# Weight tiles of a fused attention and MX feed-forward kernel: two moved to a later stage, their transposes and copies re-ordered, and the first FP4 block started in the drain

### Which function is being tuned?

```python
x = x + tanh(g_xattn[0]) * L0_xattn(layernorm(x), ctx, ctx)
x = x + tanh(g_ffn[0])   * L0_ffn(layernorm(x), gate_w, up_w, down_w)
x = x + tanh(g_xattn[1]) * L1_xattn(layernorm(x), ctx, decay, W_in, ...)
x = x + tanh(g_ffn[1])   * L1_ffn(layernorm(x), gate_up_packed, ..., down_scales)

# L0_xattn: softmax(q^T k / sqrt(512), axis=1) applied to v, for each batch
# L0_ffn:   _mx(h) @ _mx(down_w).T,  h = silu(_mx(x) @ _mx(gate_w).T) * (_mx(x) @ _mx(up_w).T)
# _mx:      per 32 values: s = max(max|t| / 448, 1e-30); float8_e4m3(t / s) * s
# L1_xattn: y = Z + mean over the sequence of a decayed scan; layernorm(y) * gamma + beta
# L1_ffn:   FP4 weights times group scales; silu(gate) * up, down, divided by its rms
```

### What does the change do?

The attention makes 22 weight tiles; tiles 22 and 23 are made in MX units 0 and 2, and the 24 others follow from unit 4. In a tick with two tiles, the second one's transposes move from between the halves of the output product to behind both, and its two copies move to the next tick. SyncE issues the loads of the context ahead of the store of a batch and the load of x. In the units after the last MX unit, the gate, up and silu work of FP4 block 0 of the first group is issued between the hidden parts of the last MX units, and taken out of the FP4 loop; weight block 8 is unpacked there too, its scales being loaded before SyncE waits for the last MX stores.

```diff
 CHUNK_TILES = 12
 FP8_MAX = 448.0
 SCALE_MIN = 1e-30
+LATE_TILES = 2
 ROUNDER_GAIN = 2.0 ** 20 - 1.0
 ROUNDER_MIN = 1.5 * 2.0 ** 14
 HIHI_HILO_LOHI = ((0, 0), (0, 1), (1, 0))
...
-    NW = 2 * CHUNK_TILES
+    NW = 2 * CHUNK_TILES - LATE_TILES
...
-        return (3 * t + 1) // 2
+        return (NW * t + B // 2) // B
...
+            if 1 <= t - 1 < B:
+                load_ct(t - 1)
             if 0 <= t - 3 < B:
                 store_x(t - 3)
             if t == B - 1:
                 yield
+            if 2 <= t + 2 < B:
+                load_c(t + 2)
             if 3 <= t + 2 < B:
                 load_x(t + 2)
-            if 1 <= t - 1 < B:
-                load_ct(t - 1)
-            if 2 <= t + 2 < B:
-                load_c(t + 2)
...
+            if at_tick(t - 2, 1) is not None:
+                w_high(at_tick(t - 2, 1))
             for k in (0, 1):
                 if at_tick(t, k) is not None:
                     w_absolute(at_tick(t, k), k)
...
-            if at_tick(t - 1, 1) is not None:
-                w_high(at_tick(t - 1, 1))
...
+            if at_tick(t - 2, 1) is not None:
+                w_low(at_tick(t - 2, 1))
             for k in (0, 1):
                 if at_tick(t, k) is not None:
                     w_round(at_tick(t, k), k)
...
-            if at_tick(t - 1, 1) is not None:
-                w_low(at_tick(t - 1, 1))
...
-            if at_tick(t - 1, 1) is not None:
-                turn_w(at_tick(t - 1, 1))
             if t == B + 1:
...
                 out(o, range(DB // 2, DB))
+            if at_tick(t - 1, 1) is not None:
+                turn_w(at_tick(t - 1, 1))
             if t == B:
...
-        w_base = {i: (i - FIRST_W) * W_SPAN // 2 // (LAST_W - FIRST_W) * 2 for i in range(FIRST_W, LAST_W)}
+        PAIR_W = 2 * CHUNK_TILES
+        w_base = {i: (i - FIRST_W) * 2 if i < PAIR_W else 4 + (i - PAIR_W) * (W_SPAN - 4) // 2 // (LAST_W - PAIR_W) * 2
+                  for i in range(FIRST_W, LAST_W)}
...
-            all_stored(sp)
             fp4_rest()
...
+                if u == 1:
+                    pe.wait_ge(w_hi, LATE_TILES)
+                    pe.wait_ge(w_lo, LATE_TILES)
...
+                if u > NU + 1:
+                    fp4_early(u)
                 if 0 <= u - 3 < NU:
                     turn_h(u - 3)
+                if u == NU + 1:
+                    fp4_early(u)
                 if 0 <= u - 4 < NU:
                     down(u - 4)
                 if u % 2 and 0 <= (u + 1) // 2 < NT:
                     turn_x((u + 1) // 2)
                 if w_at(u, 2) is not None:
                     turn_w(w_at(u, 2))
-                fp4_early(u)
+                if u <= NU:
+                    fp4_early(u)
                 if 0 <= u < NU:
                     gate_up(u)
             fp4_rest()
...
+                if i == PAIR_W:
                     attended["summary_kept"](act)
                     attended["x_stored_of"](act, LAST_B)
-                act.activation(weight_place(Ws[1], i)[0], pX[:].rearrange("p (k i) -> p k i", i=P), ACT.Copy).then_inc(w_hi, 1)
+                act.activation(weight_place(Ws[i // PAIR_W], i)[0], pX[:].rearrange("p (k i) -> p k i", i=P), ACT.Copy).then_inc(w_hi, 1)
...
+                if u > NU:
+                    fp4_early(u)
                 if 0 <= u - 3 < NU:
                     h_high(u - 3)
...
-                hi, lo = weight_place(Ws[1], i)
+                hi, lo = weight_place(Ws[i // PAIR_W], i)
                 dve.wait_ge(w_hi, i - FIRST_W + 1)
                 dve.tensor_tensor(lo, pX[:].rearrange("p (k i) -> p k i", i=P), hi.bitcast(F32), ALU.subtract).then_inc(w_lo, 1)
...
+                if NU < u <= NU + 2:
+                    add_y(visit_ending[u - 5])
+                if u > NU:
+                    fp4_early(u)
                 if 0 <= u - 3 < NU:
                     h_low(u - 3)
                 if 0 <= u - 1 < NU:
...
-                if u - 5 in visit_ending:
+                if u - 5 in visit_ending and not NU < u <= NU + 2:
                     add_y(visit_ending[u - 5])
...
-                fp4_early(u)
+                if u <= NU:
+                    fp4_early(u)
...
+    def unless_drained(body, b):
+
+        def stage(n, slot):
+            if b or not (isinstance(n, int) and n == 0):
+                body(n, slot, b)
+        return stage
...
+            if u == drain:
+                for i in range(AHEAD * BCH, (AHEAD + 1) * BCH):
+                    load_scales(i)
+                load_words(AHEAD + 1)
+
         def rest():
-            load(1, 1)
-            load_summary(1)
-            for b in range(AHEAD, FB):
+            for b in range(AHEAD + 1, FB):
                 for i in range(b * BCH, (b + 1) * BCH):
                     load_scales(i)
-                    if i == b * BCH and b + 1 < FB:
-                        load_words(b + 1)
+                if b + 1 < FB:
+                    load_words(b + 1)
+                if b == AHEAD + 1:
+                    all_stored(sp)
+                    load(1, 1)
+                    load_summary(1)
...
+            if u == drain + 1:
+                gate_group(0, 0, 0, 1)
+            if u == drain + 2:
+                gate_group(0, 0, 0, 2)
+                gate_group(0, 0, 0, 3)
+            if u == drain + 3:
+                for i in range(AHEAD * BCH, (AHEAD + 1) * BCH):
+                    weights(i)
+                product(0, 0, 0)
...
             for b in range(FB):
-                stages.append(last_block(product, b))
-                stages.append((1, lambda n, slot, b=b: gate_group(n, slot, b, 1)))
-                stages.append((1, lambda n, slot, b=b: gate_group(n, slot, b, 2)))
+                lag, of_last = last_block(product, b)
+                stages.append((lag, of_last if b != 1 else unless_drained(product, 0)))
+                stages.append((1, unless_drained(lambda n, slot, b: gate_group(n, slot, b, 1), b)))
+                stages.append((1, unless_drained(lambda n, slot, b: gate_group(n, slot, b, 2), b)))
                 stages.append(last_block(h_part, b))
-                stages.append((1, lambda n, slot, b=b: gate_group(n, slot, b, 3)))
+                stages.append((1, unless_drained(lambda n, slot, b: gate_group(n, slot, b, 3), b)))
                 if b == 1:
                     stages.append((2, add_y))
-                stages.append((1, first_group(weights, b + AHEAD)))
+                if b:
+                    stages.append((1, first_group(weights, b + AHEAD)))
                 if b in between:
                     stages.append((0, between[b]))
...
+            if u == drain + 1:
+                first_scaled(0, 0, 0)
+            if u == drain + 2:
+                silu(0, 0, 0)
 
...
             for b in range(FB):
-                stages.append((1, lambda n, slot, b=b: first_scaled(n, slot, b)))
+                stages.append((1, unless_drained(first_scaled, b)))
+                if b == 1:
+                    stages.append((1, first_group(w_hi, AHEAD)))
                 stages.append(last_block(h_part, b))
-                stages.append((1, lambda n, slot, b=b: silu(n, slot, b)))
+                stages.append((1, unless_drained(silu, b)))
                 if b == 0:
                     stages.append((2, squares_of))
-                stages.append((1, first_group(w_hi, b + AHEAD)))
+                if b:
+                    stages.append((1, first_group(w_hi, b + AHEAD)))
...
+            if u == drain + 1:
+                gate(0, 0, 0, (0, 1))
+            if u == drain + 2:
+                gate(0, 0, 0, (2, 3))
+            if u == drain + 3:
+                up(0, 0, 0)
```

More of the change, by code:

```diff
@@ L767, in mx_and_fp4 @@
     NS = 512 // BLOCK
-    FIRST_W, LAST_W = 2 * CHUNK_TILES, 4 * CHUNK_TILES
+    FIRST_W, LAST_W = 2 * CHUNK_TILES - LATE_TILES, 4 * CHUNK_TILES
     NL = 2
@@ L838, in sums_free @@
             eng.wait_ge(y_added, NV)
-        fp4 = fp4_ffn(nc, io, shared, m, place, overlay, c0_free, c2_free, all_down, first_group_stored, all_stored, banks_free, sums_free, out)
+        fp4 = fp4_ffn(nc, io, shared, m, place, overlay, c0_free, c2_free, all_down, first_group_stored, all_stored, banks_free, sums_free, NU, out)
         block = ctx.enter_context(nc.Block())
@@ L1020, in gate_up @@
                     seen.add(c)
-                    pe.wait_ge(w_hi, (c - 1) * CHUNK_TILES)
-                    pe.wait_ge(w_lo, (c - 1) * CHUNK_TILES)
+                    pe.wait_ge(w_hi, (c - 1) * CHUNK_TILES + LATE_TILES)
+                    pe.wait_ge(w_lo, (c - 1) * CHUNK_TILES + LATE_TILES)
                 if u >= 2:
@@ L1124, in w_high @@
                 act.wait_ge(w_turned, i - FIRST_W + 1)
-                if i == FIRST_W:
+                if i == PAIR_W:
                     attended["summary_kept"](act)
                     attended["x_stored_of"](act, LAST_B)
```

(10 more changed lines are left out.)

### What does the profiler show before the change?

The page is one execution under the profiler, slowest core; times in us unless marked ns, Lnnn a source line. Parts: engine busy times, 40 slices in busy tenths (PEclk is TensorE's granted clock), DMA queues, the critical chain, the costliest instruction groups (busy, mean ns, idle before and its releaser), DMA issues.

```text
span 2153.3 us, 27276 instructions
## 1 busy us (share of the span) xinstructions
PE 2059.8 (96%) x9270; PEld 1661.7 (77%) x9270; DVE 1563.2 (73%) x2891; ACT 710.5 (33%) x1247; POOL 751.9 (35%) x807
## 2 busy tenths in 40 slices
PE   6888889999999999999999999997999999999997
PEld 4666668888888888888888888876888888878886
DVE  7888768878888887665666855666786776867854
ACT  6777623333333332221231121222323223223232
POOL 7778535544544554332342422332010110110100
PEclk9999999999999999999999999999999999999999
DMA  4544322222222222233333112332011011010000
GB/s 152 186 162 152 122 74 80 78 83 84 79 78 80 83 79 79 93 123 122 117 98 98 64 54 69 114 115 88 1 50 40 11 50 40 11 50 15 26 20 20
DMA packets 96846, 168.91 MB, mean 78 GB/s; under 512 B 9267, under 2 KB 21683, under 8 KB 96708
## 3 DMA queue, kind: packets, MB, share of 16 engines
q1 hardware_dynamic: 96708, 167.14, 23.2%
HBM read 112.54 MB, written 54.56 MB: 78 GB/s over the span
## 4 chain that ended last, share of the span: by engine, by line
PE 85%; DVE 2%; ACT 1%; issue 0%; DMA 0%; SPq 0%; POOL 0%; POOLq 0%; DVEq 0%; ACTq 0%
PE pUp L113 30%; PE pY L113 22%; PE pGate L113 16%; PE pGate L1820 5%; PE pHT L113 3%; PE pHT L989 3%; PE pXT L1820 2%; PE pXT L989 1%; PE pOut L113 1%; PE pXT L1872 0%; DMA fp_scales_bc<-in_fp_scales 0%; PE pScores L113 0%; DVE x3T_lo L1603 0%; DMA x_quantised<-x_after_attention 0%; ACT x3T_hi L1754 0%
## 5 line engine op out<-in xcount | busy, mean ns | idle before, releaser
L884 POOL TENSOR_TENSOR h_quantised<-h_quantised,h_rounders 128x512 f32<-128x512 f32 x128 | 151.8, 1186 | 535.5 <-DVE h_quantised L878 535.5
L1196 DVE TENSOR_TENSOR pUp<-h_quantised,pUp 128x512 f32<-128x512 f32 x128 | 88.6, 692 | 236.7 <-ACT h_quantised L1081 236.5
L113 PE MATMUL pY<-mx_w_hi,hT_hi 128*128 128x512 f32 x512 | 213.2, 416 | 3.2 <-DVE x_quantised L1226 3.2
L113 PE MATMUL pGate<-mx_w_hi,xT_hi 128*128 128x512 f32 x512 | 208.4, 407 | 4.1 <-DVE x_quantised L878 2.9
L113 PE MATMUL pGate<-mx_w_hi,xT_lo 128*128 128x512 f32 x512 | 203.3, 397 | 0.0
L113 PE MATMUL pGate<-mx_w_lo,xT_hi 128*128 128x512 f32 x512 | 203.2, 397 | 0.0
L113 PE MATMUL pUp<-mx_w_hi,xT_lo 128*128 128x512 f32 x512 | 202.3, 395 | 0.0
L113 PE MATMUL pY<-mx_w_hi,hT_lo 128*128 128x512 f32 x512 | 202.3, 395 | 0.0
L113 PE MATMUL pUp<-mx_w_hi,xT_hi 128*128 128x512 f32 x512 | 202.2, 395 | 0.0
L113 PE MATMUL pUp<-mx_w_lo,xT_hi 128*128 128x512 f32 x512 | 202.2, 395 | 0.0
L113 PE MATMUL pY<-mx_w_lo,hT_hi 128*128 128x512 f32 x512 | 202.0, 395 | 0.0
(11 more groups left out here) (216 smaller groups left out, 5057.1 us busy)
## 6 DMA issues: line engine op xcount, KB each, us to landing
w_tiles<-in_w_tiles SPq DMA_DIRECT2D x48, 256.0 KB, 3.1
xT_hi<-x_quantisedT_hi SPq DMA_DIRECT2D x48, 256.0 KB, 2.9
xT_lo<-x_quantisedT_lo SPq DMA_DIRECT2D x48, 256.0 KB, 3.7
x_quantised<-x_after_half_ffn SPq DMA_DIRECT2D x48, 256.0 KB, 2.6
x_tiles<-in_x SPq DMA_DIRECT2D x16, 512.0 KB, 3.8
ctx_tiles<-in_ctx SPq DMA_DIRECT2D x16, 512.0 KB, 5.8
ctx_transposed<-in_ctxT SPq DMA_DIRECT2D x16, 512.0 KB, 4.9
x_after_attention<-x_tiles SPq DMA_DIRECT2D x16, 512.0 KB, 3.0
```

Source lines behind the costliest of these rows:

```text
L113: mm = pe.matmul(out, stationary[a], moving[b], start=first and n == 0, stop=last and n == 2)
L884: pool.tensor_tensor(V_, V_, A_, ALU.subtract).then_inc(sub, 1)
L1196: dve.tensor_tensor(values, V[:, u % 2], values, ALU.mult).then_inc(h_ready, 1)
```

### How fast was the old version?

| what | value |
|---|---|
| time, median of 3 runs | 2155.02 us (2154.29 to 2158.73) |
| profiled execution: time, span | 2155.07 us, 2153.3 us |
| TensorE (PE) busy | 2059.8 us, 96% |
| VectorE (DVE) busy | 1563.2 us, 73% |
| ScalarE (ACT) busy | 710.5 us, 33% |
| GpSimd (POOL) busy | 751.9 us, 35% |
| chain that ended last, by engine | PE 85%, DVE 2%, ACT 1% |

### What was expected?

With TensorE's wait for the weight bank nearly gone, VectorE was taken to bound the attention ticks. Savings of 24 + 4 + 10 - 2 = 36 us led from 2155 to about 2119 us, between 2103 and 2137 us.

### Faster or slower?

Change in run time: -1.7%.

The changed kernel took 2120.05 us, the median of 4 runs (2115.10 to 2122.84), against 2156.81 us for the kernel before beside it (2154.29 to 2158.73, 4 runs): a ratio of 0.9828, 95% interval 0.9805 to 0.9851, so it is faster by 1.7%. The forecast was 2119 us, between 2103 and 2137 us. The profiled execution took 2122.84 us, the slowest of the four, with a span of 2121.1 us.

What follows compares the result with a forecast made beforehand.

Steps and rivals of the forecast that it cites:

- The wait for the weight bank goes: Attention ticks: TensorE's 29.7 us in 8 waits for VectorE to empty the one weight bank should nearly go, low clock too.
- VectorE then bounds the ticks, 167 us busy and about 15 us of hand-overs, 182 us in place of 206: Attention from 46.48 to 252.72 us: VectorE's work plus hand-overs to ScalarE give 182 us, 24 us saved.
- Two tiles fewer take some 5 us off VectorE: Attention ticks: at five passes of 0.67 us per tile, one and a half tiles fewer cut VectorE from 172 to 167 us.
- Another 4 us in the first ticks: First attention ticks: 4 us more saved, beyond the 24 us.
- The late tiles cost 2 us in the MX units: MX units: two tiles moved there, where TensorE is busy 48.31 of 48.40 us, were charged 2 us.
- The drain gives 10 us: Drain of the MX stage: scales loaded before the last stores and first FP4 block in its gaps give 10 us.
- The feared way: Attention and MX units: TensorE waits as long at both transposes, MX units stall 5 us; near 2160 us, slower chance 0.03.

### Why was the prediction right, and which terms were off?

The change gained 36.8 us (2156.81 to 2120.05 us), and the main cause is that the second weight tile of a tick no longer makes TensorE wait in the middle of its products: with the second tile's transposes and copies alone put back at their old places the kernel took 2134.47 us, 14.4 us more. The second cause is the drain of the MX stage: with that part alone put back it took 2133.73 us, 13.7 us more. The forecast of 2119 us, 36 us less, had both, in about the right sizes. That the sum came within 1 us is partly luck: 4 us in the first ticks did not come, 3.7 us at the end of the attention were not in the sum, and the drain gave more than was forecast.

- **The wait for the weight bank goes.** Right: TensorE's waits for it fell from 29.7 us in 8 waits to 3.4 us in 7. Part of it came back as waits before the output products (12.7 us, 4.1 before), so that between the third and the last scores TensorE waited 12.4 us less in all. It was also busy 8.7 us less there (177.5 to 168.9 us, with slightly fewer instructions), with a granted clock of 0.98 in place of 0.93: the forecast had the low clock go with the wait.
- **VectorE then bounds the ticks, 167 us busy and about 15 us of hand-overs, 182 us in place of 206.** Right in mechanism and size: from the third to the last scores VectorE was busy 168.2 of 184.8 us, so 21.3 us were gained where 24 were forecast. The 15 us of hand-overs to ScalarE were 16.6 us of idle time, of which waits for ScalarE are 11.9. That VectorE is the bound was shown by giving it more to do: its statistics passes done twice (21.8 us more work in all) made the kernel 19.1 us slower, and its idle time in the ticks stayed at 17 us. TensorE was busy 168.9 us in the same stretch, as long as VectorE, but nearly all of its 16 us of idle time there are waits for VectorE, while VectorE's 13.7 us of waits for TensorE are gone.
- **Two tiles fewer take some 5 us off VectorE.** Off. VectorE was busy 3.6 us less in the ticks, and with all 24 tiles in the attention and everything else as changed the kernel took 2121.80 us, 1.8 us more, within the scatter. Against that kernel VectorE saved the instructions of one tile in the ticks, but another pass became longer: the bf16 maximum of the rounding, 0.28 us at best, took 0.50 us in the mean and up to 1.36 us. Where the order was the old one, fewer tiles seem to have paid more: the kernel with the old places, 22 tiles and the new drain gained 21.5 us, of which the drain is about 13.7, which leaves about 8 us for the two tiles and SyncE's order together; the traces, from the first to the last scores, give 4.8 us for the same (239.3 to 234.5) and 2.3 us in the new order (219.8 to 217.4). So the two parts do not seem to add in full: once the second tile no longer stops TensorE, there is less left to gain by having fewer of them. By how much less, these runs do not show.
- **Another 4 us in the first ticks.** Wrong: the third scores began at 46.48 us before and at 46.37 after. The wait of 5.3 us for the bank there was replaced by one of 4.8 us for a small VectorE copy (the sum of the state weights), which stands in VectorE's order behind the same work. The step counted the wait for the bank and not that VectorE, which ended it, was as late for the next instruction.
- **The late tiles cost 2 us in the MX units.** Right: from the first MX product to the end of the last gate and up products the profiles give 1152.5 us before and 1155.0 after; with all 24 tiles in the attention it was 1152.4 us, and in the four kernels that kept the late tiles and had another part changed 1153.6 to 1154.1.
- **The end of the attention** was not in the sum and took back some 3 us. From the last scores to the first MX product the changed kernel needed 38.4 us against 35.6 (0.8 us more were lost in the first two MX units), and the granted clock of that stretch was 0.87 against 0.95: the 24 output products on its chain took 9.9 us in place of 7.2. With one part of the change at a time put back the stretch was 37.4 to 39.0 us, at 0.84 to 0.91, so it goes with the change rather than with one execution; which part brings it stays open.
- **The drain gives 10 us.** Right in kind, a little small: 12.1 us in the traces, 13.7 us by taking it away (the earlier load of the scales and the earlier FP4 block together; they were not tried one by one). TensorE's busy time there was nearly the same (29.57 and 28.90 us) in 45.2 and 33.1 us: the gain is idle time filled, and the 9.3 us wait for scaled weights cut to 1.8 us.
- **SyncE's order**, the loads of the context ahead of a store and a load of x, was given nothing, and is worth nothing that can be measured: with the old order the kernel took 2120.95 us, 0.9 us more.
- **The feared way**, VectorE behind and TensorE waiting as long as before, which would have ended near 2160 us, came true in small part: 12.7 us of waits stand before the output products, against 4.1 us before, because the rounding of two tiles uses the outputs' banks until up to 2.6 us after TensorE is ready. They are the price of VectorE's bound, and less than what went.

Of the 32.2 us between the two profiled spans, 4.0 us come from a pause of 2.35 us and the low clock behind it in the FP4 loop of the earlier execution. The change does not touch the work at that place. With the drain and the FP4 loop put back as before, the same stretch took 663.4 us without a pause, as in the changed kernel, where the earlier profile has 667.4; and of the five profiles of kernels with one part changed, one has a pause of 2.07 us at the same place, in the changed FP4 loop. So the pause comes in some executions of either loop and is no gain of the change; what makes it is not known. The medians are 36.8 us apart and not 32.2 because the profiled execution of the changed kernel was 2.8 us above its median and the earlier one 1.7 us below; the medians were used for the sum and the traces for its parts.

### What carries over to other kernels?

When a wait between two engines is removed, add up the busy time of each engine in that stretch: the next bound is the largest of them plus the hand-overs that stay, and here that sum (167 + 15 us) came within 3 us of the measured 184.8. Two ways to lighten the same wait, one that moves it and one that makes it rarer, are not simply to be added: the rarer wait was worth some 5 to 8 us while it still stopped the engine (with SyncE's new order in it), and about 2 us when it no longer did. To show which engine bounds a stretch, give it harmless work and see whether it shows one for one, and look whether it still waits for the other.

### What was not expected of the hardware?

One VectorE pass, a bf16 maximum within SBUF, took 0.28 us or several times that, depending on what GpSimd did. In the changed kernel (start us, us; the GpSimd line is two instructions of equal length, so the second runs from about 80.25 to 81.53 us):

```profile
78.98 2.55 POOL L323 TENSOR_TENSOR k_lo<-ctx_tiles,k_hi 128x512 fp32r<-128x512 f32 x2
80.32 1.36 DVE L517 TENSOR_SCALAR w_rounders<-w_rounders 128x512 bf16<-128x512 bf16 x1
```

The pass starts just behind the GpSimd instruction and ends, at 81.68 us, 0.15 us after it; the copies of this pass with no GpSimd work beside them took 0.28 to 0.30 us. It is so everywhere: in the seven profiles together, all 81 of these passes that took longer than 0.31 us started while a GpSimd instruction ran and ended 0.15 us after its end, and the 255 others took 0.28 to 0.30 us. By the Trainium skill (SBUF — State Buffer, "SBUF: two separate sides") VectorE and GpSimd share a pair of SBUF ports; a VectorE instruction in a two-port mode (or with two SBUF inputs, against a GpSimd instruction that reads SBUF) or a GpSimd instruction holds the pair for the whole instruction, and the other is blocked. This trace agrees, with 1.36 against 0.28 us. That this pass runs in such a mode no run shows, and no experiment here moved the GpSimd work. Such a blocked time stands in the trace as a longer VectorE instruction and not as a wait, and so counts as busy.
